# Delta scan: tokens and results moved by indirect DMA, and A + 1 as one factor in the swapping heads

**Profiler page.** How to read it: one execution, slowest core, us unless ns; L and a number is a source line. 1 busy time by engine, 2 the same in 40 slices (tenths; PEclk the granted TensorE clock), 3 DMA queues, 4 the chain that set the end, 5 groups by cost and what they waited for, 6 DMA issues and landing times. The chain is left out here.

```text
span 5040.3 us, 147499 instructions
## 1 busy us (share of the span) xinstructions
PE 3834.1 (76%) x61716; PEld 2853.7 (57%) x61716; DVE 2369.7 (47%) x5852; ACT 1774.4 (35%) x3250; POOL 1112.4 (22%) x1093
## 2 busy tenths in 40 slices
PE   6403479838889888889898997788579997879626
PEld 5302445527666766666666674566457774545425
DVE  5550334345555555555555564455611115755622
ACT  1101125414444444444444442333233332324312
POOL 0015210024434334343434230000000001111034
PEclk6556669959999999999999998899879996978859
DMA  1212200000000000000000002112010000000034
GB/s 53 53 47 51 49 1 1 1 7 4 4 12 4 12 4 12 4 12 4 12 4 12 8 8 78 61 73 81 22 34 0 0 0 5 1 5 1 7 83 147
DMA packets 98898, 122.77 MB, mean 24 GB/s; under 512 B 13425, under 2 KB 77691, under 8 KB 98299
## 3 DMA queue, kind: packets, MB, share of 16 engines
q1 hardware_dynamic: 84347, 88.00, 6.3%
q0 software_dynamic: 13952, 25.97, 1.7%
HBM read 82.36 MB, written 31.47 MB: 23 GB/s over the span
## 5 line engine op out<-in xcount | busy, mean ns | idle before, releaser
L2936 PE MATMUL d_pB<-d_lev 64*64 64x64 f32 x4096 | 295.4, 221 | 8.9 <-issue 8.8
L2939 PE MATMUL d_pB<-d_lev,ident 64*64 64x64 f32 x4096 | 292.6, 219 | 2.7 <-issue 2.7
L3394 DVE TENSOR_TENSOR d_lev<-d_pA,d_lev 128x384 f32<-128x384 f32 x384 | 210.7, 555 | 155.7 <-PE d_pA L2924 154.8
L2203 POOL MEMSET a_zeros<- 128x512 f32 x2 | 1.1, 525 | 1233.9 <-POOLq L178 1233.9
L632 ACT ACTIVATE f2e_hid<-f2e_pH,f2e_b 128x500 f32<-128x500 f32 x256 | 173.5, 678 | 269.4 <-PE f2e_pH L605 268.3
L3155 ACT ACTIVATE d_lev<-d_pB 128x384 f32<-128x384 f32 x384 | 182.2, 487 | 234.6 <-PE d_pB L2939 234.1
L2924 PE MATMUL d_pA<-d_lev 64*64 64x128 f32 x3072 | 250.3, 273 | 18.6 <-issue 18.6
L2916 PEld LDWEIGHTS d_pA<-d_lev 64*64 64x64 f32 x4096 | 170.5, 133 | 153.2 <-issue 150.7
L595 PEld LDWEIGHTS f2e_pY<-f2e_w,f2e_hid 128*125 128x125 f32 x2048 | 231.7, 188 | 23.1 <-issue 22.1
L2916 PE MATMUL d_pA<-d_lev 64*64 64x64 f32 x4096 | 236.2, 231 | 9.5 <-issue 6.7
L605 PE MATMUL f2e_pH<-f_xT,f2e_w 128*128 x512 | 227.0, 586 | 19.1 <-DMA f2e_w<-in_L_ffn_w 19.1
(11 more groups left out here) (661 smaller groups left out, 10640.5 us busy)
## 6 DMA issues: line engine op xcount, KB each, us to landing
a_kT<-in_L_attn_k SPq DMA_DIRECT2D x16, 900.0 KB, 4.6
a_vT<-in_L_attn_v SPq DMA_DIRECT2D x16, 900.0 KB, 6.3
k_kept<-d_part_o SPq DMA_DIRECT2D x32, 250.0 KB
o_kept<-k_kept SPq DMA_DIRECT2D x16, 448.0 KB
tok_xT<-in_xT SPq DMA_DIRECT2D x16, 375.0 KB
f_rows<-f_outbox SPq DMA_DIRECT2D x12, 448.0 KB
f_outbox<-f0g_blank SPq DMA_DIRECT2D x2, 1980.0 KB
f_inbox<-f3g_blank SPq DMA_DIRECT2D x1, 2925.0 KB, 19.2
```

The source lines that it names most:

```text
L2936: nc.tensor.matmul(far[half(1 - r), 2, j, :], swap[half(r), A, j, :], swap[half(r), X_, j, :], start=True, stop=False)
L2939: mm = nc.tensor.matmul(far[half(1 - r), 2, j, :], core.ident[half(r), half(r)], swap[half(r), X_, j, :], start=False, stop=True)
L3394: nc.vector.tensor_tensor(stay[:, A:X_ + 1:T - A], near, before[:, X_ - 2:X_ + 1], ALU.add).then_inc(S["stay_ready"], 1)
```

**Starting point.**

- median of 3 runs: 5041.52 us (5026.76 to 5058.08)
- profiled execution: 5042.01 us, span 5040.3 us, mean granted clock 0.861
- PE, PEld busy: 3834.1 us (76%), 2853.7 us (57%)
- DVE, ACT, POOL busy: 2369.7 us (47%), 1774.4 us (35%), 1112.4 us (22%)
- stores of the scan's result, first and last start: 1425.3 us, 3072.8 us

**Task.**

```python
scores = jax.nn.softmax((h @ Wgate).astype(jnp.float32), axis=-1)
rw, sel = jax.lax.top_k(scores, TOPK)
rw = rw / jnp.sum(rw, axis=-1, keepdims=True)
w_full = jnp.zeros((Bs, Ls, E), jnp.float32).at[bi, li, sel].set(rw)
m = jnp.transpose(w_full > 0, (2, 0, 1))
q = _l2norm(_silu(h @ Wq).reshape(Bs, Ls, H, DK))
k = _l2norm(_silu(h @ Wk).reshape(Bs, Ls, H, DK))
v = _silu(h @ Wv).reshape(Bs, Ls, H, DV)
beta = jax.nn.sigmoid(h @ Wb)
g = -jnp.exp(A_log) * jax.nn.softplus((h @ Wa).astype(jnp.float32) + dt_bias)
beta_e = beta[None] * m[..., None]
g_e = jnp.where(m[..., None], g[None], 0.0)
...
def step(S, x):
    qt, kt, vt, bt, gt = x
    S = S * jnp.exp(gt)[..., None, None]
    kv = jnp.einsum('bhk,ebhkv->ebhv', kt, S)
    delta = (vt[None] - kv) * bt[..., None]
    S = S + kt[None, :, :, :, None] * delta[..., None, :]
    ot = jnp.einsum('bhk,ebhkv->ebhv', qt * scale, S)
    return (S, ot)
_, o = jax.lax.scan(step, S0, xs)
o = jnp.moveaxis(o, 0, 2)
core = jnp.einsum('ble,eblhv->blhv', w_full, o)
```

**Patch.**

- Each of a token's two copies becomes a row of 146 numbers (the normalised token, beta and g of 8 heads, its destination, its weight). GpSimd scatters the rows by slot into a DRAM inbox; one load for each half of a pair brings 4 tiles, and TensorE transposes their tokens. An earlier stage writes blank rows with destinations past the end into the inbox.
- A tile's result is multiplied by its weights on VectorE and scattered by token into two DRAM planes, one for each choice, which an earlier stage clears. Both planes are fetched for a pair, GpSimd adds and squares them, VectorE reduces the squares.
- The sums of rates are made for 4 tiles at once.
- For the heads that swap, VectorE makes A + 1 after each copy of ScalarE (levels 1 to 4), and one product by A + 1 stands where a product by A and one by the identity were summed in PSUM. The middle factor's product moves ahead of the signal for the staying heads.
- GpSimd's and SyncE's programs of the scan are written out for all pairs, where GpSimd had a loop.

```diff
+            def _(sp):
+                sp.wait_ge(blank_made, 2)
+                sp.dma_start(mail.inbox[0:SLOT_ROWS].rearrange("(p j) d -> p j d", p=128), blank[:]).then_inc(blank_sent, 16)
+                sp.wait_ge(blank_sent, 16)
             @block.gpsimd
...
+                nc.gpsimd.memset(blank[:], 0.0).then_inc(blank_made, 1)
+                pool.wait_ge(blank_made, 1)
+                nc.gpsimd.iota(blank[:, :, Mail.DEST:Mail.DEST + 1], [[1, SLOT_ROWS // 128], [0, 1]], base=2 * B * L,
+                               channel_multiplier=SLOT_ROWS // 128, allow_small_or_imprecise_dtypes=True).then_inc(blank_made, 1)
...
+                whole = 2 * B * L // 128
+                sp.dma_start(mail.planes[0:whole * 128].rearrange("(j p) n -> p j n", p=128),
+                             core.zero[:].unsqueeze(1).to_broadcast([128, whole, HW_])).then_inc(mail.planes_cleared, 16)
+                sp.dma_start(mail.planes[whole * 128:2 * B * L], core.zero[0:2 * B * L - whole * 128, :]
+                             ).then_inc(mail.planes_cleared, 16)
...
+class Mail:
+    BG, DEST, W, ROW = D, D + 2 * H, D + 2 * H + 1, D + 2 * H + 2
+    def __init__(self, core):
+        self.inbox = core.nc.dram_tensor("k4_inbox", (SLOT_ROWS + 2 * B * L, self.ROW), F32).ap()
+        self.planes = core.nc.dram_tensor("k4_planes", (2 * B * L + SLOT_ROWS, HW_), F32).ap()
+        self.planes_cleared = core.sem("k4_cleared")
...
+                    step(nc.vector.tensor_scalar(key[:, :, 0:2], slot2[:], float(c * CH), float(CH), ALU.is_ge, ALU.mult))
+                    step(nc.vector.tensor_tensor(at[:], at[:], key[:, :, 0:2], ALU.add))
+                step(nc.vector.tensor_copy(r.meta[:, :, :, Mail.DEST - D], own[:]))
+                step(nc.vector.tensor_copy(r.meta[:, :, :, Mail.W - D], w2[:]))
+                step(nc.vector.tensor_scalar(own[:], own[:], float(SLOT_ROWS), None, ALU.add))
+                step(nc.vector.tensor_tensor(at[:], at[:], own[:], ALU.subtract))
+                step(nc.vector.tensor_tensor(at[:], at[:], taken[:], ALU.mult))
+                step(nc.vector.tensor_tensor(r.to[:], at[:], own[:], ALU.add))
...
+                def load(m, u):
+                    q = 2 * m + u
+                    sp.wait_ge(S["put"], 16 * 4 * TB * (m + 1))
+                    if m:
+                        sp.wait_ge(S["xT_there"], q - 1)
+                        sp.wait_ge(S["rates_ready"], q - 1)
+                    sp.dma_start(got[u][:], mail.inbox[q * HALF * 128:(q + 1) * HALF * 128].rearrange("(j p) d -> p j d", p=128)
+                                 ).then_inc(S[f"got_in{u}"], 16)
+                def fetch(m):
+                    for j in range(4):
+                        sp.wait_ge(S[f"sent{j}"], 16 * (2 * m + 2))
+                    if m:
+                        sp.wait_ge(S["squared"], 2 * TB * m)
+                        sp.wait_ge(S["stored"], 16 * len(WIDTHS) * m)
+                    for k in range(2):
+                        first = k * B * L + 2 * m * L
+                        for some in WIDTHS:
+                            sp.dma_start(plane[some, :, k, :], mail.planes[first:first + 2 * L].rearrange("(t p) n -> p t n", p=P)[some]
+                                         ).then_inc(S["plane_in"], 16)
+                def store(m):
+                    sp.wait_ge(S["summed"], 2 * TB * (m + 1))
+                    for some in WIDTHS:
+                        sp.dma_start(kept[2 * m * L:2 * (m + 1) * L].rearrange("(t p) n -> p t n", p=P)[some], plane[some, :, 0, :]
+                                     ).then_inc(S["stored"], 16)
...
-                def gather(m):
-                    pe.wait_ge(S["xn"], m * 4 + 4)
-                    pe.wait_ge(S["oh_ready"], m * 4 + 4)
-                    for b in range(2):
-                        for t in range(TB):
-                            mm = nc.tensor.matmul(pA[b][:, 0:SLOTS], xn[:, b, t, :], oh[:, b, t, :], start=t == 0, stop=t == TB - 1)
-                        mm.then_inc(S["x_there"], 1)
...
-                def rates(m, n):
-                    pe.wait_ge(S["meta"], m + 1)
...
-                        for t in range(TB):
-                            for b in range(2):
-                                mm = nc.tensor.matmul(pC[1][half(b), c * 2 * H:(c + 1) * 2 * H], oh[:, b, t, c * CH:(c + 1) * CH],
-                                                      bgt[:, b * TB + t, :], start=t == 0, stop=t == TB - 1)
-                    mm.then_inc(S["rates_there"], 1)
...
-                def turn_weights(m, upper):
-                    banks = pM if upper else pA
...
-                            for t in range(TB):
-                                for b in range(2):
-                                    mm = nc.tensor.matmul(banks[i][half(b), j * L + t * P:j * L + (t + 1) * P],
-                                                          ohw[:, b, t, c * CH:(c + 1) * CH], core.ident[0:P, 0:P],
-                                                          start=True, stop=True)
-                        mm.then_inc(S["ohT_there"], 1)
-                def tokens(m, upper, t, banks):
-                    hold(pe, S["pe_held"])
-                    for c in range(4 * upper, 4 * upper + 4):
-                        for b in range(2):
-                            mm = nc.tensor.matmul(banks[b][0:P, :], ohT[half(b), c, t * P:(t + 1) * P], o[half(b), c, :],
-                                                  start=c == 4 * upper, stop=c == 4 * upper + 3)
...
+                def turn_x(m, u):
+                    pe.wait_ge(S[f"got_in{u}"], 16 * m + 16)
+                    for i in range(HALF):
+                        mm = nc.tensor.transpose(pA[0][:, i * 128:(i + 1) * 128], got[u][:, i, 0:D], core.ident[:])
+                    mm.then_inc(S["xT_there"], 1)
...
-                def sums(n, T):
-                    pe.wait_ge(S["bg_ready"], n + 1)
+                def sums(m, u):
+                    pe.wait_ge(S["rates_ready"], 2 * m + u + 1)
+                    mine = bgs[:, HALF * u:HALF * (u + 1)]
                     hold(pe, S["pe_held"])
-                    nc.tensor.matmul(pC[1][:, 0:H], upto[:], bg[:, T, 1, :], start=True, stop=True)
+                    nc.tensor.matmul(pC[1][:, 0:HALF * H].rearrange("p (c h) -> p c h", c=HALF), upto[:], mine[:, :, 1, :],
+                                     start=True, stop=True)
                     for par in range(2):
-                        mm = nc.tensor.matmul(pC[1][half(par), H:2 * H].rearrange("p (b h) -> p b h", b=2), core.ones[:, 0:CH],
-                                              bg[:, T, 2:4, par:H:2], start=True, stop=True)
+                        mm = nc.tensor.matmul(pC[1][half(par), HALF * H:2 * HALF * H].rearrange("p (c b h) -> p c b h", c=HALF, b=2),
...
                 def turn(n, T):
@@ -2926,18 +2964,17 @@
                                 else:
                                     mm = nc.tensor.matmul(near[half(r), 2, j, :], stay[half(r), A, j, :], stay[half(r), X_, j, :],
                                                           start=True, stop=True)
-                        mm.then_inc(S["stay_there"], 1)
-                        for j in range(2):
                             if lv < NL - 1:
                                 for r in range(2):
                                     nc.tensor.matmul(far[half(1 - r), 1, j, :], swap[half(r), A, j, :], swap[half(r), T, j, :],
                                                      start=True, stop=True)
+                        mm.then_inc(S["stay_there"], 1)
+                        pe.wait_ge(S["plus_ready"], (n * (NL - 2) + lv - 2) * 2 + g + 1)
+                        hold(pe, S["pe_held"])
+                        for j in range(2):
                             for r in range(2):
-                                nc.tensor.matmul(far[half(1 - r), 2, j, :], swap[half(r), A, j, :], swap[half(r), X_, j, :],
-                                                 start=True, stop=False)
-                            for r in range(2):
-                                mm = nc.tensor.matmul(far[half(1 - r), 2, j, :], core.ident[half(r), half(r)], swap[half(r), X_, j, :],
-                                                      start=False, stop=True)
+                                mm = nc.tensor.matmul(far[half(1 - r), 2, j, :], plus[half(r), g, j, :], swap[half(r), X_, j, :],
+                                                      start=True, stop=True)
...
+                def second_rows(m):
+                    act.wait_ge(S["rows_ready"], 5 * m + 5)
+                    nc.scalar.activation(rows[:, :, 1, 0:D], rows[:, :, 0, 0:D], ACT.Copy).then_inc(S["copied"], 1)
+                def copy_x(m, u):
+                    act.wait_ge(S["xT_there"], 2 * m + u + 1)
+                    nc.scalar.activation(xT[:, HALF * u:HALF * (u + 1), :].rearrange("p c i -> p (c i)"), pA[0][:, :], ACT.Copy
```

(155 more changed lines are left out.)

324 lines of the change are left out of this document (130 added, 194 removed).

**Outcome.** Slower: a run takes 0.98% more time than it did.

The changed kernel takes 5088.25 us (median of 6 runs, 5079.86 to 5112.01) where the kernel before takes 5045.85 (6 runs, 5026.76 to 5058.08): a ratio of 1.0098, 95% interval 1.0067 to 1.0129. It is slower by 1%, where 6% faster was forecast.

The account below looks back on a forecast made before the run. The prediction took TensorE to bound the scan and summed savings of 40 us per pair, 320 in eight, less about 30 given back at routing and the ends: 5041 - 290 = 4750 us, range 4655 to 4880.

Parts of the forecast that it names:

- TensorE is the limit, and the one-hot work stands in series on it: In the scan, TensorE is busy 214 of 244 us per pair; removing its one-hot work saves about 30 us per pair.
- token products: TensorE's products in the scan that carry results back to tokens; removing them was to save 14.8 us per pair.
- The ends give back 30 us: Routing's extra small steps, the first scatter and load, and the last fetch and join cost about 30 us in all.
- Dropping the identity products saves 14 us per pair on TensorE: In the scan's levels, 504 identity products, two every 0.055 us, were worth 14 us per pair, not the 35.5 us shown.
- The addition leaves 6 to 8 us of the gain: VectorE's 64 additions per pair, about 286 ns each (18 us), leave 6 to 8 of the identity products' 14 us.
- GpSimd stays off the path: In the scan, GpSimd's 16 transfers per pair (19 us) and 10 us of joining replace about 23 us of one-hot work.
- The slower way out: Additions and waits for indirect transfers make VectorE and GpSimd the limit: 1.5 us more per tile, 5137 us; slower 0.04.

**Why the prediction was wrong.**

The forecast was 4750 us (4655 to 4880) and faster at 92%; the kernel takes 5088.25. The main cause is the addition A + 1 on VectorE, which stood still behind GpSimd's operations. Both of its operands lie in SBUF. In the changed kernel the durations of its 512 executions add up to 341 us, not the 146 us of 286 ns each; 215 of them were held, and they ended about 150 ns after an operation of GpSimd had ended. With one operand taken from PSUM, at the same place with the same waits (and without the + 1), all took 271 to 294 ns and the kernel 4924.03 us: the waiting behind GpSimd costs 164 us.

The Trainium skill, page "SBUF — State Buffer", section "Who interferes with whom", has this rule: a VectorE instruction with two SBUF inputs contends with a GpSimd instruction that reads SBUF, and one with at most one SBUF input, outside the modes in which VectorE uses two ports, does not. With that rule the traces agree on both sides: up to 2747 ns with two SBUF operands, at most 294 ns with one.

Point by point, each row is the step between two kernels. The kernels are: before (5049.82 us beside these runs); with the transfers but the identity products put back and no addition (4874.5); with the identity products dropped as well and nothing in their place (4822.29); with the factor made on VectorE from one operand in PSUM (4924.03); and the changed kernel (5088.25). The kernels of 4822.29 and 4924.03 us leave out the + 1. The last column is the step in the scan alone, from its first to its last result, in one trace of each kernel:

| step | forecast, us | whole kernel, us | scan alone, us |
|---|---|---|---|
| tokens, rates and results by indirect transfers | less 264, plus 30 at the ends | 5049.82 to 4874.5: less 175 | 1884.0 to 1719.6: less 164 |
| identity products dropped, nothing put in their place | less 112 (14 per pair) | 4874.5 to 4822.29: less 52 | 1719.6 to 1630.7: less 89 |
| the addition, waiting for nobody | plus 48 to 64 | 4822.29 to 4924.03: plus 102 | 1630.7 to 1747.6: plus 117 |
| the addition, waiting for GpSimd | 0 | 4924.03 to 5088.25: plus 164 | 1747.6 to 1917.5: plus 170 |

The two columns differ by what the stages ahead of the scan do, where no edit acts: the same 3276 products took 482 us at a granted clock of 0.78 with the transfers alone and 517 us at 0.72 without identity products or addition.

- *TensorE is the limit, and the one-hot work stands in series on it.* Right in kind. The tiles that carried it took 34 to 40 us and the plain ones 25 to 28, and with the transfers alone the kernel gained 3.2%. A little too large: a pair lost 28 us of TensorE's work, near the forecast 30, but its idle time rose from 28.6 to 33.2 us, where I had counted on some 7 us less. Of the token products, 14.8 us per pair were counted as fully serial; the two tiles that held half of them and little else were longer by only about 2 us each than with the transfers alone. And the first position of a pair grew from 26.6 to 31.7 us; in five of six pairs TensorE stood for 3.4 us there ahead of its first level's second half, and the profile puts it to no engine that it waited for. What that is stays open.
- *The ends give back 30 us.* They give back almost nothing: from before to the transfers alone the routing grew by 6.4 us and the end by 9.6, but the start of the scan to its first result shrank by 15 (93 to 78); no one-hot matrices have to be built first there.
- *Dropping the identity products saves 14 us per pair on TensorE.* Nearly right. The whole kernel without them gained only 52 us, but its scan 89, and a steady pair 11.9 us (221.6 to 209.7). Most of the difference, 34 us, lies ahead of the scan, at the lower clock.
- *The addition leaves 6 to 8 us of the gain.* This is the step that failed: the wait behind GpSimd stood in the sum at nothing and cost 164 us. The addition was priced from a neighbour that reads PSUM, `d_tt<-d_pB,d_lev` at 286 ns, and the addition reads SBUF twice. The kernel before already had two-SBUF operations in trouble: the scaling of q and k had a median of 692 ns and a mean of 999 in one pair, a maximum of 1652, while a 512-wide operation that reads PSUM held 689 with next to no spread. The mean above the median in that group was the warning. Even with nobody in its way it costs 102 us, where 48 to 64 were forecast and dropping the products gained 52 (117 against 89 in the scan), so the replacement loses without GpSimd too. It stands in VectorE's queue ahead of the other heads' additions: with one operand in PSUM VectorE stood for 110 us ahead of these operations, waiting for ScalarE's copies, and TensorE for 83 us, waiting for the other heads' additions, where it waited 27 us for them without the operation.
- *GpSimd stays off the path.* Its load was right (103 of 240 us busy), the conclusion was not. Hardly anything waits for its results (VectorE 6.8 us in the whole scan), but it holds VectorE. And the transfers themselves let it loose: with one-hot matrices a step of GpSimd waited in each tile for VectorE's copy of that tile's rates, 20.9 us in 240; with rates ready for four tiles this wait is gone and the 1.9 us of squares slide under VectorE's fourth level. The scatters have a part of their own: the 25 longest additions, 61 of the 193 us lost, began in the last 0.66 us of one and then also waited for the squares. So the same A + 1 costs 34 us in the kernel before (5084.28 against 5049.82) and 214 on top of the transfers (5088.25 against 4874.5). Putting a wait at that step of the changed kernel, until VectorE has made its last A + 1 of the tile being solved, brought it to 4971.83 us, 116 less, by an added wait alone.
- *The slower way out*, every tile 1.5 us longer, 5137 us, named VectorE's additions and had a chance of 4%. The additions did it, but not as that sentence has it. VectorE is busy for 165 us of a pair of 247 and is not the limit by its load, and the transfers were not waited for in the steady pairs. The plain tiles grew by 1.5 to 7.5 us, those that had carried the one-hot work shrank by 5 to 7.4, and the two nearly cancel. The ratio of 1.0098 lies at the border between slower by over 1% and within 1%, with 4% for each.

The granted clock fell from 0.97 to 0.92 in the steady pairs of the changed kernel; with the transfers alone it was 0.95 to 0.96. Over the whole scan it was 0.925 in the changed kernel and 0.962 with one operand in PSUM. TensorE's waits for the addition differ by 94 us between these two (112.0 and 18.1). Of a steady pair TensorE is idle for 53 us in the changed kernel, 45 with one operand in PSUM and 29 in the kernel before. So the lower clock goes with the waits behind GpSimd, but how much of the 164 us is the clock's was not measured.

**What to carry to other kernels.**

Before pricing an addition on VectorE, look at where both operands lie and what GpSimd does at that moment; take the price from a group with the same kinds of operands, and compare mean, median and maximum, since a mean well above the median is a collision and not a size. When a transfer or a batch makes data ready earlier, list who had been waiting for it: a wait that is dropped moves a whole engine's work, here under a stage that it could hold up. Of two changes bundled into one time, run each alone and both together, as here one is worth 3.2%, the other costs 0.8% alone and 4.4% on top of it. And before a step is priced from the difference of two whole times, compare the stages that no edit touches: here they moved by 34 us, and a gain of 89 us in the scan looked like 52.

**What the runs showed of the hardware.**

- A VectorE operation of 128 elements with two SBUF operands that begins under an elementwise operation of GpSimd ends about 149 ns after it (145 to 163 over 215 additions); one of 512 elements ends about 547 ns after it. Alone they take about 285 and 692 ns. So, worked out from these, the first 140 ns go on, and the pass over the elements (about 1 ns each) begins when GpSimd has ended.
- GpSimd's transfers held VectorE only in part. Fourteen additions that began under a scatter of rows took 281 to 285 ns. Of 26 that began under a scatter of a result, 25 began 0.63 to 0.66 us before its end and waited until the squares behind it had ended; one that began 0.52 us before its end took 276 ns. Why is open.
- It works the other way too: GpSimd's spread of the rates took 1491 ns (median of 64) in the kernel with the transfers alone, where 62 of the 64 ran beside the scaling of q and k, and 1042 ns in the same kernel with the added wait, where only one did.
- An indirect transfer that writes 128 rows of 2 KB to DRAM took 1035 ns of GpSimd (median of 64) and landed 3.1 us after its issue; rows of 584 bytes took 1187 ns. Neither was waited for in the steady pairs.
- The transfer of 15872 KB of zeros to the planes landed in 43.9 us beside the attention stage. The stages up to the routing took 488 us without it and 482 us with it in the kernel with the transfers alone, so no time of its own can be seen.
